# Patch embedding, biased attention and a two-of-eight mixture on one core: leading queries on all 128 partitions, and one tail product for both samples of a pair

### What does this kernel compute?

```python
emb = patches @ W + b                                # 64 x 36 x 256
h = concat([cls, emb]) + pos_emb; h = concat([h, txt], axis=1)     # 64 x 69 x 256

def attn(x):                                         # x = layernorm(h)
    Q, K, V = (x @ W.T for W in (W_Q, W_K, W_V))     # 16 heads of 16
    a = Q @ K.T / sqrt(16) + slopes * min(k - q, 0)  # causal
    a = softmax(where(k <= q, a, -inf))
    return (a @ V) @ W_O.T
h = h + attn(layernorm(h))

def ffn(x):                                          # x = layernorm(h)
    gates = one_hot(top 2 of x @ w_gate.T) * softmax of the two logits
    return sum over e of gates[e] * ((x @ w_in[e].T) @ w_out[e].T)
return h + ffn(layernorm(h))
```

### What does the change do?

The lead works on 128 partitions. Queries 1 and 3 lie on partitions 0 to 63 and queries 2 and 4 on 64 to 127 (`lq`), and keys and values of the five tokens stand twice, once in each half (`lkv`), which comes from token columns stored twice in `xt_hi` and `xt_lo`. So there are two products for the scores and two for the values, each of 128x1280, in place of four and four of 64x1280, and between a product on GpSimd and its sum on VectorE lies a step or more of the group. The value product is laid out key, head, dimension, as its operands are, where it was head, dimension, key; its sum now reads with a stride. TensorE projects keys and values in five units (128 rows, 512 columns) and the queries in a sixth, in place of five of 64 rows and 2 x 384 columns.

The tail of both samples of a pair is one product with a block-diagonal `ptail`: the first sample's 40 rows at partitions 0 to 39 and columns 0 to 63, the second's at 64 to 103 and columns 64 to 127, with `vtail` stacked alike. The turning of V's tail takes half as many transposes of 104 columns in place of 40; the probabilities of the 5 keys are written twice, turned as 104 columns, and copied out of PSUM by two copies of 40x64 in place of one of 40x128. The clears at the start of the attention, of other tiles now (`ptail`, `vrep`, `probs_lead`), stand behind the first split of the queries on DVE.

```diff
--- before.py
+++ after.py
...
 TAIL = HC * LEAD
-TAIL_ROWS = 72
+LQ = (LEAD - 1) // 2
+LEAD_UNITS = LEAD + 1
+TAIL_ROWS = 64 + TAIL
...
-        vtail = msb("vtail", [TAIL_ROWS, 2, GS, DC, HC, VW])
+        vtail = msb("vtail", [TAIL_ROWS, 2, GP, DC, HC, VW])
...
-        vrep = msb("vrep", [P, DC, GS, HC, LEAD])
+        vrep = msb("vrep", [P, DC, GP, 2, 64])
...
-        probs_lead = msb("probs_lead", [P, HC, LEAD])
+        probs_lead = msb("probs_lead", [P, 2, 64])
...
-                        few = vrep[:, c, 2 * pair + i].rearrange("p h k -> p (h k)")
-                        last = nc.tensor.transpose(psum[0:TAIL, M_BANK + 1, columns], few, ident[:])
+                for c in range(DC):
+                    few = vrep[:, c, pair].rearrange("p u k -> p (u k)")[:, 0:TAIL_ROWS]
+                    last = nc.tensor.transpose(psum[0:TAIL_ROWS, M_BANK + 1, c * P:(c + 1) * P], few, ident[:])
                 last.then_inc(vn_ready, 1)
 
             def scores(par, step, s):
...
                                         probs[:, 2 * j:2 * j + 2, :].rearrange("p h k -> p (h k)"), ident[:])
-                nc.tensor.transpose(psum[0:TAIL, TAIL_BANK, 0:P], probs_lead[:].rearrange("p h k -> p (h k)"), ident[:]
+                nc.tensor.transpose(psum[0:TAIL_ROWS, TAIL_BANK, 0:P],
+                                    probs_lead[:].rearrange("p u k -> p (u k)")[:, 0:TAIL_ROWS], ident[:]
                                     ).then_inc(pt_ready, 1)
 
...
+                mm(psum[:, O_BANK, c * HC * VW:(c + 1) * HC * VW], ptail[:, c, :],
+                   vtail[:, par, i, c].rearrange("p h v -> p (h v)"), start=True, stop=False, skip_group_check=True)
                 for sample in range(2):
                     rows = slice(64 * sample, 64 * sample + 64)
                     dst = psum[rows, O_BANK, c * HC * VW:(c + 1) * HC * VW]
-                    mm(dst, ptail[:, c, rows], vtail[:, par, 2 * i + sample, c].rearrange("p h v -> p (h v)"),
-                       start=True, stop=False, skip_group_check=True)
                     for j in range(HC // 2):
                         last = mm(dst[:, j * HV:(j + 1) * HV], pt[:, c, j, rows],
...
-            def lead_project(t):
-
-                if t >= 3:
-                    pe.wait_ge(lead_in, t - 2)
-                if t == 0:
-                    pe.wait_ge(lead_lo, 1)
-                for half in range(2):
-                    w = slice(half * 3 * D // 2, (half + 1) * 3 * D // 2)
+            def lead_project(n):
+
+                if n == 0:
+                    pe.wait_ge(lead_lo, 2)
+                if n >= 4:
+                    pe.wait_ge(lead_in, n - 3)
+                if n < LEAD:
+                    units = [(lead_bank(n), slice(n * P, (n + 1) * P), slice(D, 3 * D))]
+                else:
+                    units = [(lead_bank(n)[:, k * D:(k + 1) * D], slice((2 * k + 1) * P + B, (2 * k + 2) * P + B),
+                              slice(0, D)) for k in range(LQ)]
+                for dst, tokens, w in units:
                     for c in range(DC):
-                        last = mm3(lead_bank(t)[:, half, :], xt_hi[:, c, t, :], xt_lo[:, c, t, :],
-                                   wqkv_hi[:, c, w], wqkv_lo[:, c, w], c == 0, c == DC - 1)
+                        x_hi = xt_hi[:, c].rearrange("p t u b -> p (t u b)")[:, tokens]
+                        x_lo = xt_lo[:, c].rearrange("p t u b -> p (t u b)")[:, tokens]
+                        last = mm3(dst, x_hi, x_lo, wqkv_hi[:, c, w], wqkv_lo[:, c, w], c == 0, c == DC - 1)
                 last.then_inc(lead_proj, 1)
 
             def lead_turn(g):
 
-                pe.wait_ge(lead_sum, 2 * (LEAD - 1))
+                pe.wait_ge(lead_sum, 2 * LQ)
                 pe.wait_ge(v_main, (g + 1) * 2 + 2)
                 pe.wait_ge(v_tail, (g + 1) * 2 + 2)
                 for c in range(DC):
-                    for t in range(LEAD):
-                        o = lqkv[:, t, 0 if t else 2, c * P:(c + 1) * P]
...
+            lead_project(5)
             pe.wait_ge(pads_ready, 2)
             pe.wait_ge(zeros_ready, 8)
-            pe.wait_ge(lead_in, LEAD)
             scores(0, 0, 0)
...
+                lead = probs_lead[:, :, 0:TAIL].rearrange("p u (h k) -> p u h k", h=HC)
+                few = shifted[:, :, 0:LEAD].rearrange("p (o h) k -> p o h k", o=1)
+                nc.scalar.activation(lead, few.to_broadcast([P, 2, HC, LEAD]), ACT.Exp)
...
 
             def probs_turned(step, s):
                 c = step % DC
                 act.wait_ge(pt_ready, s + 1)
                 after(act, pv_ready, s - 1)
-                copy(ptail[0:TAIL, c, :], psum[0:TAIL, TAIL_BANK, 0:P])
+                for first in (0, 64):
+                    rows, queries = slice(first, first + TAIL), slice(first, first + 64)
+                    copy(ptail[rows, c, queries], psum[rows, TAIL_BANK, queries])
                 copy(pt[:, c], psum[:, PT_BANK, :].rearrange("p (j q) -> p j q", q=P)).then_inc(pt_done, 1)
 
             def out_turned(pair):
...
-            copy(xt_hi[:], feat_tb[:, :, 0:LEAD, :]).then_inc(lead_hi, 1)
+            for u in range(2):
+                copy(xt_hi[:, :, :, u, :], feat_tb[:, :, 0:LEAD, :]).then_inc(lead_hi, 1)
...
 
+                if is_group(g, 0):
+                    pool.wait_ge(tail_zeroed, 1)
                 pool.wait_ge(vt_ready, g + 1)
                 few = vt[:].rearrange("p c (s o t) -> p (c s) o t", s=GS, o=1)[:, :, :, 0:LEAD]
+                rep = vrep[:, :, :, :, 0:TAIL].rearrange("p c i u (h k) -> p (c i u) h k", h=HC)
                 one = iota[:, 1:2].rearrange("p (a b c) -> p a b c", a=1, b=1)
-                nc.gpsimd.tensor_tensor(out=vrep[:].rearrange("p c s h k -> p (c s) h k"),
-                                        in0=few.to_broadcast([P, DC * GS, HC, LEAD]),
+                nc.gpsimd.tensor_tensor(out=rep, in0=few.to_broadcast([P, DC * GS, HC, LEAD]),
                                         in1=one.to_broadcast([P, DC * GS, HC, LEAD]), op=ALU.mult
                                         ).then_inc(vrep_ready, 1)
...
             def lead_products(n):
 
                 if n == 0:
-                    pool.wait_ge(lead_in, LEAD)
...
-                q = n % (LEAD - 1)
-                if n < LEAD - 1:
-                    out = lprod[:].rearrange("b (k d) -> b k d", k=LEAD)
-                    left = lqkv[:, q + 1, 0:1, :].to_broadcast([B, LEAD, D])
-                    right = lqkv[:, :, 1, :]
+                if n < LQ:
+                    out = lprod[:].rearrange("p (k d) -> p k d", k=LEAD)
+                    left = lq[:, n:n + 1, :].to_broadcast([P, LEAD, D])
+                    right = lkv[:, :, 0, :]
                 else:
                     pool.wait_ge(lead_probs, 1)
-                    out = lprod[:].rearrange("b (h d k) -> b h d k", h=H, k=LEAD)
-                    left = lscore[:, q].rearrange("b k (h o) -> b h o k", o=1).to_broadcast([B, H, HD, LEAD])
-                    right = lqkv[:, :, 2, :].rearrange("b k (h d) -> b h d k", h=H)
+                    out = lprod[:].rearrange("p (k h d) -> p k h d", k=LEAD, h=H)
+                    left = lscore[:, n - LQ].rearrange("p k (h o) -> p k h o", o=1).to_broadcast([P, LEAD, H, HD])
+                    right = lkv[:, :, 1, :].rearrange("p k (h d) -> p k h d", h=H)
                 nc.gpsimd.tensor_tensor(out=out, in0=left, in1=right, op=ALU.mult).then_inc(lead_prod, 1)
...
-                    if is_group(g, 0):
-                        lead_products(step)
-                    if is_group(g, 1) and step >= 2:
-                        lead_products(step + 2)
-                    if is_group(g, 2) and step < 2:
-                        lead_products(step + 6)
+                    if is_group(g, 0) and step % 2 == 0:
+                        lead_products(step // 2)
+                    if is_group(g, 1) and step == 3:
+                        lead_products(2)
+                    if is_group(g, 2) and step == 1:
+                        lead_products(3)
...
                 dve.wait_ge(vn_ready, g * 2 + (pair + 1))
-                dst = vtail[0:TAIL, par, 2 * pair:2 * pair + 2].rearrange("p s c h v -> p (s c) h v")[:, :, :, 0:HD]
-                src = psum[0:TAIL, M_BANK + 1, :].rearrange("p (n h d) -> p n h d", n=2 * DC, h=HC)
-                mask = tail_mask[:].rearrange("p (o h l) -> p o h l", o=1, l=1).to_broadcast([TAIL, 2 * DC, HC, HD])
+                dst = vtail[:, par, pair, :, :, 0:HD]
+                src = psum[0:TAIL_ROWS, M_BANK + 1, 0:D].rearrange("p (c h d) -> p c h d", c=DC, h=HC)
+                mask = tail_mask[:].rearrange("p (o h l) -> p o h l", o=1, l=1).to_broadcast([TAIL_ROWS, DC, HC, HD])
                 tt(out=dst, in0=src, in1=mask, op=ALU.mult).then_inc(v_tail, 1)
 
...
             def lead_sums(n):
 
                 dve.wait_ge(lead_prod, n + 1)
-                q = n % (LEAD - 1)
-                if n < LEAD - 1:
```

(115 more changed lines are left out.)

2 lines of the change are left out of this document (1 added, 1 removed).

### Where does the old version spend its time?

The page is one execution under the profiler, slowest core; times in us unless marked ns, Lnnn a source line. Parts: engine busy times, 40 slices in busy tenths (PEclk is TensorE's granted clock), DMA queues, the critical chain, the costliest instruction groups (busy, mean ns, idle before and its releaser), DMA issues.

```text
span 825.1 us, 16317 instructions
## 1 busy us (share of the span) xinstructions
PE 736.5 (89%) x5061; PEld 619.9 (75%) x5061; DVE 515.0 (62%) x1352; ACT 403.3 (49%) x1027; POOL 405.9 (49%) x430
## 2 busy tenths in 40 slices
PE   5888687787699999999999999969999999999997
PEld 4777476676678888888888888847777677677774
DVE  2586435466425555555555555438888888888884
ACT  3644345234235555555555556425555455555553
POOL 1344135546633433344444433315767766666776
PEclk9988779778679999999999999979999999999999
DMA  9630000002000202020200202000000000000000
GB/s 291 263 105 0 1 1 1 1 1 102 0 1 8 97 0 102 0 102 0 83 18 0 102 2 103 2 0 8 19 19 19 13 19 21 17 16 17 15 19 23
DMA packets 13783, 33.21 MB, mean 40 GB/s; under 512 B 2218, under 2 KB 8941, under 8 KB 11699
## 3 DMA queue, kind: packets, MB, share of 16 engines
q1 hardware_dynamic: 13750, 32.78, 11.9%
HBM read 28.25 MB, written 4.52 MB: 40 GB/s over the span
## 4 chain that ended last, share of the span: by engine, by line
PE 45%; DVE 22%; issue 14%; POOL 10%; ACT 5%; SPq 2%; DMA 1%; DVEq 1%; POOLq 0%; ACTq 0%
PE psum L395 8%; PE psum L397 7%; PE psum L396 7%; PE psum L543 7%; PE psum L526 3%; POOL kbd_hi L1013 3%; POOL kbd_lo L1013 3%; POOL lprod L1032 3%; DVE kr_lo L1200 3%; PE psum L523 2%; DVE normed L1156 2%; DVE gtmp L1388 2%; PE psum L507 2%; PE psum L480 2%; PE psum L482 2%
## 5 line engine op out<-in xcount | busy, mean ns | idle before, releaser
L1013 POOL TENSOR_TENSOR kbd_hi<-kr_hi,head_mask 128x560 fp32r<-128x560 f32 x64 | 71.9, 1124 | 197.2 <-DVE kr_lo L1200 132.4
L395 PE MATMUL psum<-me,x_h 128*128 128x512 f32 (+1 forms) x280 | 119.0, 425 | 0.1
L920 ACT ACTIVATE scaled<-psum,gtmp 128x256 f32<-128x256 f32 (+1 forms) x210 | 88.2, 471 | 62.8 <-DVE gtmp L1392 38.0
L396 PE MATMUL psum<-me,x_l 128*128 128x512 f32 (+1 forms) x280 | 110.5, 395 | 0.0
L397 PE MATMUL psum<-me,x_h 128*128 128x512 f32 (+1 forms) x280 | 110.3, 394 | 0.0
L526 PEld LDWEIGHTS psum<-v,normed 128*64 128x64 f32 x1024 | 74.5, 144 | 0.0
L526 PE MATMUL psum<-v,normed 128*64 128x34 f32 x1024 | 74.0, 225 | 0.0
L1013 POOL TENSOR_TENSOR kbd_lo<-kr_lo,head_mask 128x560 fp32r<-128x560 f32 x64 | 72.4, 1131 | 0.0
L1071 POOL TENSOR_TENSOR of_l<-feat,of_h 128x256 fp32r<-128x256 f32 (+1 forms) x35 | 30.0, 858 | 82.9 <-ACT of_h L714 82.9
L1216 DVE TENSOR_REDUCE rowmax<-psum 128x8 f32<-128x552 f32 x64 | 46.9, 732 | 38.0 <-PE psum L397 35.8
L495 PE MATMUL psum<-bias_r,bias_l 70*128 70x280 bf16 x128 | 39.0, 305 | 32.2 <-POOL kbd_lo L1013 25.6
(11 more groups left out here) (154 smaller groups left out, 1994.7 us busy)
## 6 DMA issues: line engine op xcount, KB each, us to landing
win_s<-in_w_in SPq DMA_DIRECT2D x8, 1024.0 KB, 4.9
wout_s<-in_w_out SPq DMA_DIRECT2D x8, 1024.0 KB, 6.9
xs<-in_x_t SPq DMA_DIRECT2D x9, 768.0 KB, 7.7
out<-hid SPq DMA_DIRECT2D x69, 64.0 KB, 1.9
hid<-in_base SPq DMA_DIRECT2D x1, 1792.0 KB, 12.4
win_s<-in_w_patch SPq DMA_DIRECT2D x1, 768.0 KB
raw_qkv<-in_w_qkv SPq DMA_DIRECT2D x1, 768.0 KB, 7.8
hid<-in_base SPq DMA_DIRECT2D x1, 256.0 KB, 8.8
```

The source lines that it names most:

```text
L395: mm(dst, l_hi, r_hi, start=start, stop=False)
L396: mm(dst, l_lo, r_hi, start=False, stop=False)
L920: nc.scalar.activation(scaled[0:rows, e - DVE_E, :], psum[0:rows, e2, (e % 2) * D:(e % 2 + 1) * D], ACT.Copy, scale=gtmp[0:rows, 6 + j, e: ...
L1013: last = nc.gpsimd.tensor_tensor(out=dst[:, c], in0=k, in1=mask, op=ALU.mult)
```

### What were the times without the change?

| | before |
|---|---|
| time, median of 3 runs | 824.62 us (815.7 to 825.52) |
| the profiled execution: own time, span | 826.87 us, 825.1 us |
| busy, share of the span: PE / weight load / DVE / ACT / POOL | 89% / 75% / 62% / 49% / 49% |
| TensorE clock granted, mean | 0.936 |
| TensorE clock granted in 40 slices of 20.6 us, in tenths | 9988779778679999999999999979999999999999 |
| chain that ended last, by engine | PE 45%, DVE 22%, issue 14%, POOL 10%, ACT 5% |
| DVE clears `vtail` before the first projection, on the chain, at 103.6 us | 1.88 us |
| first group starts, lead ends, attention is steady after | about 125 us, 241 us, 249 us |

### Faster or slower?

The edit saved 4.3% of the run time.

The changed kernel took 787.48 us, median of 4 runs (783.12 to 794.68), against 823.99 us before; the ratio is 0.957, 95% interval 0.949 to 0.966. The profiled execution of it was its slowest, 794.68 us, 7.2 us above its median, where that of the kernel before was 2.9 us above its own; so the two spans differ by 32.4 us and the medians by 36.5.

A forecast was written before the change was run, and what follows sets the result against it. The lead's work on GpSimd and VectorE was taken to starve TensorE in the first three groups; steady groups keep TensorE nearly full. 824.6 - 25 (lead) - 2 (start) - 8 (steady groups) = 790 us, 8 in 10 between 774 and 806.

The forecast's parts named there:

- 25 us by the lead: First three attention groups: halving the lead's products, with less lag and a sooner clock, saves 25 us in all.
- 2 us at the start of the attention: Start of the attention: the clear of 1.88 us leaves the path, gaining about 2 us.
- 8 us in the steady groups: Steady groups: fewer tail products and transposes on TensorE, less a wait, save 0.6 us a group, 8 us for 13.
- The clock of the first three groups: First three groups, before the change: TensorE starves and is granted a clock of about 0.7, against 1.00 when steady.
- 20 of 25 by less work: Lead: GpSimd loses 18.8 us and VectorE 5.9 us of work; about 20 of these 25 us lie on the chain.
- The clock comes back sooner, a few us: First groups: with less waiting TensorE's clock returns sooner, for which a few us were added.
- The value products: Lead on GpSimd: four of 4.7 us become two, at 2.9 us each in the score products' layout; sums 1.48 us.
- part of TensorE's saving would turn into waiting: Steady groups: some 10 us of each run through ScalarE, VectorE and GpSimd, where TensorE waits; 0.6 us a group remains.
- a tail product less: Steady groups: TensorE loses one of two tail products a step; two were counted per group, at 0.2 us each.
- the turnings of V: Steady groups: four transposes fewer a group on TensorE, about 0.1 us each, counted as 0.3 us a group.
- The strongest way to end slower: Attention: ScalarE's second copy costs 17 us over 64 steps, lead saves only 10; about 830 us, no chance of its own.

### Why was the prediction right, and where its terms were off?

The prediction was 790 us, from 25 us by the lead, 2 us at the start of the attention and 8 us in the steady groups. Measured were 787.5 us, a gain of 36.5 us against the 35 predicted. The direction, the size and the place of most of the gain held; the inner shares did not all. That the total came within 3 us is in part luck: by the traces the stretches that the change touches gave 38.4 us in place of 35, and the last stage, which varies between executions of the same code, took 6.0 us back. The clock of the first three groups, which I took as about 0.7 from the last of them, was 0.85, 0.80 and 0.71.

**The main cause.** In its first groups the attention was held up by the small chain of the leading queries, which stands in line on GpSimd and VectorE with the work that TensorE waits for: GpSimd waited 31.6 us for VectorE's sums ahead of the lead's products, and in groups 0 to 3 TensorE waited 19.2 us for the keys that GpSimd spreads behind these products. After the change it was 6.1 and 1.1 us. With the lead part of the change alone the kernel took 798.3 us, about 26 us less than before, and its steady groups kept their old pace; with the tail part alone it took 811.3 us, about 11 us less, and the wait for the keys stayed at 19.4 us. Together that is the measured gain, within intervals of some 8 us to either side of each.

**Less work or a better order?** I had put about 20 of the lead's 25 us down to less work on the chain and the rest to lag and clock. Four kernels, all with the changed tail (one block-diagonal product for a pair), show how it divides in the stretch from the first spread of keys to group 3's expert product: the tail part alone (old order, much work), the changed kernel with each product and sum done twice, the changed kernel with each of them cut in two halves that stand where the old eight stood, and the changed kernel.

| us for groups 0 to 3 | old order (eight, each waiting for the last sum) | new order (four, a step or more apart) |
|---|---|---|
| much work | 142.6 (GpSimd 30.1, VectorE 11.8) | 124.8 (GpSimd 21.5, VectorE 15.5) |
| little work | 124.9 (GpSimd 11.3, VectorE 8.3) | 117.6 (GpSimd 10.6, VectorE 7.8) |

Less work alone gives 17.7 us, the new order with work still doubled 17.8, both 25.0. The second of these is not the order pure: GpSimd had 8.6 us less to do than before, VectorE 3.7 us more. So the step "20 of 25 by less work" is near for the first one taken, but either of the two would have brought most of it; what was shown is that they overlap, not that one of them is the cause. Undoing just one afterwards costs some 7 us in that stretch: 7.2 with the work doubled, 7.3 with the halves in the old order, 7.9 with the new products packed into adjacent steps. By the whole times it was 12, 7 and 21 us. TensorE's waits in groups 0 to 3 tell the two apart:

| TensorE's wait, us | for the spread keys | for VectorE's shifted scores |
|---|---|---|
| old order, much work | 19.4 | 5.9 |
| old order, little work (halves) | 9.0 | 4.3 |
| little work, packed | 9.1 | 4.3 |
| new order, work done twice | 1.1 | 12.5 |
| changed kernel | 1.1 | 7.8 |

With product and sum a step or more apart the wait for the keys is gone whatever the work; more work then shows as a longer wait for VectorE, whose lead sums stand ahead of the scores in its line.

**What the gain consists of.** Between the kernel with only the new tail and the changed one, TensorE's busy time in groups 0 to 3 fell from 113.2 to 100.9 us and its idle time from 29.3 to 16.7 (sums of the stretches). The lead's products never run on TensorE. Its smaller projection of the lead is 0.5 of the 12.3 us (3.55 to 3.08 us within the stretch); the rest goes with the clock (the 194 matrix instructions of group 1 kept TensorE busy for 26.2 us at 0.84 and for 21.7 us at 1.00): it was granted at 0.88, 0.84, 0.71 and 0.88 in groups 0 to 3 with only the new tail, at 0.95, 1.00, 0.93 and 0.83 in the changed kernel. "The clock comes back sooner, a few us" was thus too small a word for it. The Trainium skill (TensorE: Matmul & The Clock Gate, Part 1: The HAM clock gate) has two levels, 1.2 and 2.4 GHz. The trace agrees: the two-microsecond stretches of groups 2 and 3 of the changed kernel read 1.00 or 0.50 but where they hold a change from one to the other. The same section says that "activity releases the throttle"; in the changed kernel the clock came back at about 218 us, behind 8 us in which TensorE was busy throughout.

**The value products.** I took 2.9 us for each, as for the score products, and 1.48 us for their sums. They took 2.37 and 2.43 us: the new layout moved the stride from GpSimd's operands to VectorE's. The Trainium skill (GPSIMD Engine Reference, section 7, Performance pitfalls for Q7 kernels) puts a read of SBUF with a step over 8 bytes at half as much again. By the trace it is more here: 4.69 us for the product that read its values with a step of 768 words and its probabilities with one of 16, 2.37 us for the one that reads the values in a row and each probability 16 times over, on twice the partitions. What either operand costs alone was not measured. Both misses are small beside the 25 us and of opposite sign.

**The start.** The clears left the path: TensorE waited 3.05 us in place of 5.04 for the first split of the queries. That is the predicted 2 us, and it repeats: 5.04 us in both profiled kernels with the old clears, 3.04 or 3.05 in all six executions with the moved ones. The first spread of keys itself came 1.8 us earlier, which measures little, as it lies between 113.0 and 119.8 us in the traces with the moved clears. TensorE's first instruction after its idle time, first of the kernel before, then of the changed one:

```profile
106.52 0.55 PE L395 MATMUL psum<-xg_hi,wqkv_hi 128*128 128x256 f32 x1 [5.04 <-DVE xg_lo L1321]
```

```profile
104.52 0.55 PE L401 MATMUL psum<-xg_hi,wqkv_hi 128*128 128x256 f32 x1 [3.05 <-DVE xg_lo L1333]
```

**The steady groups.** Predicted were 0.6 us a group for 13 groups, because part of TensorE's saving would turn into waiting; measured were 0.52 (23.40 to 22.88 us in group 5). TensorE's busy time fell by 1.16 us in the group (22.72 to 21.56), and new waits of 0.60 us for `kr_lo` (the split of the keys by ScalarE and VectorE) and 0.16 us for ScalarE's output ahead of the expert product go with it (TensorE's idle time in the group rose from 0.7 to 1.3 us): that step held as put. Its parts were off: a tail product less is worth 0.14 us a step, not 0.2 (1.31 to 1.17 us from its start to the turning behind the product with V; why no more was not isolated); the turnings of V gave 0.42 us a group, not 0.3. Where I had 8 us for 13 groups, the tail part alone took 5.1 us off groups 0 to 3 and 6.3 us off groups 4 to 15. On top of the lead part it took 6.2 us off groups 4 to 15 but only 0.7 us off groups 0 to 3 (118.3 to 117.6), where group 3 lost 3.2 us to the lower clock told of below; 6.9 us in all.

**The other side.** The strongest way to end slower was that ScalarE's second small copy, put at 0.27 us, would lie on the chain in all 64 steps, and that most of the lead's saving would turn into waiting. With two copies each took 0.22 us, and ScalarE had 1.05 us more work in a steady group of 22.9 us, yet the group got shorter: ScalarE waits for VectorE's shifted scores just behind the copies, 39.1 us in ten groups before and 28.0 us in about ten groups after. With the lead part alone groups 0 to 3 took 118.3 in place of 147.7 us, so that saving was not swallowed.

**What stays open.** With the new work packed into adjacent steps the median was 808.9 us, 21 us above the changed kernel, of which the trace of one execution shows 8. And the last stage, the same code in all kernels, took between 279.9 and 291.9 us in the profiled executions; what moves it was not tried.

### What carries over to other kernels?

When a small side chain takes turns on engines that also feed the critical one, read its cost from the stretch in which it runs against a stretch without it (here 33 to 44 us a group against 23.4), not from its busy time. Making it smaller and setting its producer and consumer a step apart each removed most of that cost (17.7 and 17.8 of 25 us in the stretch, the latter with some of the work gone too); the second of them added only some 7 us of 25, so do the cheaper first and measure again. Which of the two binds is read from what the critical engine waits for: here the spread keys for the order, VectorE's scores for the work. A saving on the critical engine in a loop that was all but full (22.7 of 23.4 us) came out at less than half, as the next dependency took over: 1.16 us less work, 0.52 us less time.

### What did the runs show of the hardware that I had not expected?

A pause of TensorE can cost more than itself. In the changed kernel the lead's results are turned and kept between groups 2 and 3. TensorE in stretches of 2 us (PE busy, then the others; the clock is the third value from the end):

```profile
204.00:206.00 2.00, 1.13 (x9) 0.78 (x7) 0.76 (x2) 1.15 (x3) 0.00 (x0) 1.00 0.00 0
206.00:208.00 2.00, 1.18 (x6) 0.67 (x6) 0.00 (x0) 0.70 (x1) 0.00 (x0) 0.91 0.00 0
208.00:210.00 2.00, 1.65 (x8) 1.52 (x8) 0.00 (x0) 0.00 (x0) 0.00 (x0) 0.50 0.03 8
...
214.00:216.00 2.00, 2.00 (x11) 1.97 (x10) 0.15 (x1) 0.00 (x0) 0.00 (x0) 0.50 0.00 0
216.00:218.00 2.00, 2.00 (x11) 1.81 (x10) 0.87 (x3) 1.51 (x4) 0.00 (x0) 0.53 0.00 0
218.00:220.00 2.00, 2.00 (x27) 1.83 (x26) 1.92 (x4) 1.03 (x3) 0.00 (x0) 1.00 0.00 0
```

TensorE was idle for 1.7 us of the 4 us to 208, and then ran at half its clock until about 218, although busy nearly throughout. Group 3 took 30.3 us, and 30.4 in the second profiled execution; in the kernel with the doubled work, where the half clock fell into group 2 (0.83 there, 1.00 in group 3), group 3 took 26.6 us. So about 3.7 us of the gain are given back in a group that has no lead product left. A pause did not always bring the half clock with it: with the doubled work TensorE was idle at the same turning for 2.0 of 4 us (218 to 222 us of that trace) and kept the full clock, and with the lead part alone it was idle for 1.9 us in group 2, groups 1 to 3 all ran at 1.00, and group 3 took 27.1 us. What decides between the two was not isolated.

Also, a reduction by VectorE over 5 values took 1.48 us where they lie side by side and 2.43 us where they lie 256 words apart, for the same 1280 values in each partition.
